# Layer 1's opening reordered around the router, with casts moved to ScalarE, the Gelu table loaded early and the setup rearranged

**Profiler page.** One profiled execution on the slowest core, in us unless ns is written; L12 is line 12 of the kernel. 1 busy time (PEld: TensorE's weight loads), 2 busy tenths in 40 slices (PEclk: granted clock), 3 DMA queues, 4 the chain that ended last, 5 costly groups with the idle time before them and its releaser, 6 DMA issues.

```text
span 1242.1 us, 30886 instructions
## 1 busy us (share of the span) xinstructions
PE 1125.1 (91%) x12848; PEld 783.9 (63%) x12848; DVE 809.2 (65%) x1902; ACT 519.7 (42%) x937; POOL 258.2 (21%) x576
## 2 busy tenths in 40 slices
PE   6499988999999999999899998999889999999877
PEld 5287744777456774668647775477745777467653
DVE  6864785558765597646875578555876559754663
ACT  4233355432553336433363334633355332643135
POOL 1202024020331104211132202402034110411113
PEclk9789999999999999999999999999999999999899
DMA  7000300003000030001200031000300003000130
GB/s 259 19 3 2 90 16 28 3 2 91 19 25 3 2 91 25 19 3 39 55 23 20 2 80 26 28 3 2 90 18 27 3 2 91 16 19 3 36 69 11
DMA packets 34651, 42.25 MB, mean 34 GB/s; under 512 B 3560, under 2 KB 29296, under 8 KB 34480
## 3 DMA queue, kind: packets, MB, share of 16 engines
q1 hardware_dynamic: 34512, 40.27, 12.2%
HBM read 25.06 MB, written 15.20 MB: 32 GB/s over the span
## 4 chain that ended last, share of the span: by engine, by line
PE 70%; DVE 15%; DMA 6%; issue 4%; ACT 4%; POOL 1%; SPq 0%; POOLq 0%; ACTq 0%; DVEq 0%
PE banks L543 13%; PE banks L527 7%; PE banks L528 7%; PE banks L529 7%; DVE mx L1515 6%; PE banks L886 5%; PE banks L751 5%; DMA KS<-scratch 4%; PE banks L536 4%; PE banks L870 3%; PE banks L730 3%; PE banks L858 2%; PE banks L773 2%; ACT big L1081 2%; PE banks L720 1%
## 5 line engine op out<-in xcount | busy, mean ns | idle before, releaser
L1515 DVE TENSOR_REDUCE mx<-banks 128x1 f32<-128x384 f32 (+3 forms) x352 | 204.4, 632 | 41.3 <-PE banks L858 39.1
L1081 ACT ACTIVATE big<-banks 128x512 f32<-128x512 f32 (+1 forms) x352 | 177.0, 560 | 110.8 <-PE banks L870 108.4
L1159 POOL TENSOR_SCALAR_AFFINE_SELECT big<-big 128x128 f32<-128x128 f32 (+2 forms) x352 | 123.2, 350 | 449.6 <-ACT big L1081 439.7
L933 ACT ACTIVATE big<-banks 128x512 f32<-128x512 f32 x192 | 114.5, 599 | 159.9 <-PE banks L529 146.5
L1141 POOL TENSOR_SCALAR_AFFINE_SELECT big<-big 64x512 f32<-64x512 f32 x128 | 83.9, 656 | 352.3 <-ACT big L1026 337.8
L858 PE MATMUL banks<-KS,QS 96*128 96x384 bf16 (+3 forms) x512 | 119.1, 303 | 0.0
L870 PE MATMUL banks<-QS,KS 98*128 98x256 bf16 (+3 forms) x512 | 112.9, 302 | 3.3 <-DMA QS<-mrows 2.4
L1062 ACT ACTIVATE act<-banks,small 128x512 f32<-128x512 f32 x64 | 44.0, 688 | 155.7 <-PE banks L529 155.7
L886 PE MATMUL banks<-big 128*32 128x512 f32 (+3 forms) x1024 | 95.7, 451 | 11.2 <-POOL big L1159 11.1
L1011 ACT ACTIVATE act<-banks 128x512 f32<-128x512 f32 x64 | 38.3, 599 | 150.1 <-PE banks L529 150.1
L1397 DVE SCALAR_TENSOR_TENSOR glu<-act,banks 128x512 f32<-128x512 f32 x64 | 43.8, 685 | 83.5 <-ACT act L1011 81.2
(11 more groups left out here) (238 smaller groups left out, 2208.1 us busy)
## 6 DMA issues: line engine op xcount, KB each, us to landing
scratch<-big SPq DMA_DIRECT2D x16, 384.0 KB, 2.6
QS<-scratch SPq DMA_DIRECT2D x32, 192.0 KB, 4.1
KS<-scratch SPq DMA_DIRECT2D x32, 192.0 KB, 5.5
scratch<-big SPq DMA_DIRECT2D x16, 256.0 KB, 2.2
xin<-in_x SPq DMA_DIRECT2D x8, 256.0 KB, 2.8
x<-in_x SPq DMA_DIRECT2D x8, 256.0 KB, 3.0
scratch<-big SPq DMA_DIRECT2D x16, 128.0 KB, 1.8
out<-hn SPq DMA_DIRECT2D x8, 256.0 KB, 2.4
```

Of the source, the lines that this page charges most:

```text
L933: scalar.activation(dst, src, ACT.Copy).then_inc(sem[done], 1)
L1081: scalar.activation(ring[:, m % RING, 0:w * k], bank(b, ("scores1", m))[:, 0:w * k], ACT.Exp)\
L1159: pool.affine_select(out=block_, in_=block_, compare_op=ALU.is_ge, fill=0.0, base=0, pattern=[[0, k], [1, P]], channel_multiplier=-1).then ...
L1515: dve.reduce_max(mx1[:, 0, t, h0:h0 + k], bank(b, ("rough1", slot))[:, 0:w * k].rearrange("p (h k) -> p h k", h=k), AX)\
```

**Old kernel.**

| | before |
|---|---|
| median of 3 runs | 1246.24 us (1238.27 to 1247.71) |
| profiled execution, its own time | 1243.81 us |
| span of the profiled execution | 1242.1 us |
| mean granted clock of TensorE | 0.973 |
| TensorE (PE) busy | 1125.1 us, 91% |
| VectorE (DVE) busy | 809.2 us, 65% |
| ScalarE (ACT) busy | 519.7 us, 42% |
| GpSimd (POOL) busy | 258.2 us, 21% |
| chain that ended last | PE 70%, DVE 15%, DMA 6%, issue 4%, ACT 4%, POOL 1% |

**Reference program.**

```python
xn = layernorm(x)                       # layer 0
# attention: rmsnorm * gamma, 16 heads of 64, segments of 64 tokens, causal,
#            16 learned memory keys and values in front of each segment
# experts: w = routing_weights(xn); h = silu(xn @ Wg[e]) * (xn @ Wu[e]); sum_e w[e] * (h @ Wd[e])
x = x + attn0(xn) + ffn0(xn)

xn = layernorm(x)                       # layer 1
q, k, v = split(xn @ w_qkv)             # 16 heads of 8, width 128
q, k = rope(q), rope(k)
att = softmax(where(causal, q @ k.T / sqrt(8), -inf))
idx = argmax(softmax(xn @ Wg + bg))     # one of 8 experts per token
h = gelu(einsum('th,ehi->tei', xn, W1) + b1)       # exact gelu
x = x + (att @ v) @ w_out + (h @ W2 + b2)[idx]
```

**Modification.** In setup:
- The routing weights of the first sequence are turned (transposed on TensorE) behind its first scores, no longer ahead of them.
- KS's first rows are cleared at the very start, and its rows of -1 are loaded by DMA; both were fills by VectorE ahead of the first glu. Layer 1's weights are staged elsewhere, and their rounding and remainders are done inside the first sequence.

In layer 0, an expert's wb product (the weights spread over partitions) follows its gate and up products.

In layer 1's opening:
- The next sequence's eight query products, which stood in one row ahead of the turn of the normed tokens (x1T), are spread: six ahead of it (0 to 5), one behind it, one behind the values product.
- The rotation products follow the router's product; the turn of the pick (the argmax one-hot) stands among them, and the values product behind.
- The rounding of the rotated parts and the f16 copies of the next sequence's queries move from VectorE to ScalarE. Query and key parts are stored in alternation, each under a semaphore of its own.
- The next sequence's rough products, their masks included, come behind the first expert instead of behind the sixth.
- A Gelu of one column loads the Gelu table behind the last tanh.
- The layer norm's bias is added by VectorE; GpSimd keeps the power alone. The next sequence's z product comes one slot later (TURN_Z 22 to 23).

```diff
-EXPERT_AT = {5: 6, 11: 7}
+EXPERT_AT = {2: 5, 5: 6, 11: 7}
-TURN_X, TURN_Z = 22, 22
+TURN_X, TURN_Z = 22, 23
-Q_FIRST = 2
+Q_FIRST, Q_SECOND, Q_THIRD = 1, 6, 7
...
+            load("minus", key_rows, "layer1")
...
 # SyncE
-                for part, first, n in Q_TERMS:
-                    sp.wait_ge(sem["rope"], up("rope", (4, 6, 7)[part]))
+                for m, (part, first, n) in enumerate(Q_TERMS):
+                    parts, at = K_TERMS[m]
+                    if m < 2:
+                        sp.wait_ge(sem["rope_cast"], up("rope_cast", 2 * m + 1))
+                    else:
+                        sp.wait_ge(sem["rope"], up("rope", 9))
...
 # TensorE, setup
-            turn_weights(first, claim_first)
-            pe.wait_ge(s_rows, 1)
-            pe.wait_ge(s_const, 5)
-            pe.wait_ge(s_split, 3)
-            pe.wait_ge(loads["layer0"], 16 * 7)
+            pe.wait_ge(s_rows, 2)
...
+                    if a == 0 and b == 0:
+                        turn_weights(up, claim)
+                        pe.wait_ge(s_const, 5)
+                        pe.wait_ge(s_split, 3)
+                        pe.wait_ge(loads["layer0"], 16 * 7)
                     expert0(4 * a)
                     expert0(4 * a + 1)
...
 # TensorE, opening of layer 1
-                    queries(up_next, claim_next, 0, range(Q_FIRST, HH))
+                    queries(up_next, claim_next, 0, range(Q_FIRST, Q_SECOND))
...
+                if more:
+                    queries(up_next, claim_next, 0, range(Q_SECOND, Q_THIRD))
                 o = claim("z1")
...
+                pe.wait_ge(sem["splits1"], up("splits1", 2))
+                for j in range(4):
+                    o = claim(("rope", j))
+                    three(o, [w[:, j, :] for w in qk1], [m[:, :] for m in xTs]).then_inc(sem["rope_in"], 1)
+                    if j == 2:
+                        turn(claim("pick"), ...)
                 o = claim("v1")
...
+                if more:
+                    queries(up_next, claim_next, 0, range(Q_THIRD, HH))
...
-                for e in range(NE):
+                hidden(0)
+                if more:
+                    rough0(up_next, claim_next, 0)
+                for e in range(1, NE):
                     if e not in EXPERT_AT.values():
                         hidden(e)
-
-                if more:
-                    rough0(up_next, claim_next, 0)
...
 # ScalarE
                     tanh0(4 * a + 3)
+                    if a:
+                        scalar.activation(warm[:, :], half[:, 0:1], ACT.Gelu)
...
+                def cast_queries(heads):
+                    if more:
+                        scalar.wait_ge(sem["rough_made"], up("rough_made", 2 * NT))
+                        for h in heads:
+                            copy(up_next, q16[:, h, :], q32[:, h, :], "q_copied", h + 1, "q16_made")
+
+                def round_part(n, j, part):
+                    copy(up, pq[:, j, part, :], tmp[:, 2 * j + part, :], "rope", (3, 6, 7, 8)[n], "rope_cast")
+
                 if more:
-                    queries(b + 1, 0, range(HH))
-
+                    queries(b + 1, 0, range(Q_SECOND))
                 copy(up, xT[:, :], bank(b, "x1T"), "x1T_made", 1, "x1T_copied")
+                if more:
+                    queries(b + 1, 0, range(Q_SECOND, Q_THIRD))
+                cast_queries(range(6))
+                round_part(0, 0, 0)
...
+                if more:
+                    queries(b + 1, 0, range(Q_THIRD, HH))
+                cast_queries(range(6, HH))
+                round_part(1, 1, 0)
+                gelu(0)
+                round_part(2, 0, 1)
+                round_part(3, 1, 1)
...
 # VectorE
-                else:
-                    remainder("w1", w1, 4)
...
-                    dve.memset(KS[0:MROW, :, :, :], 0.0).then_inc(s_minus, 1)
-                    dve.memset(KS[MROW:MROW + 2, :, :, :], -1.0).then_inc(s_minus, 1)
...
-                dve.wait_ge(sem["rough_made"], up("rough_made", 2 * NT))
                 if more:
-                    queries16(up_next, 0, range(HH))
                     maxima0(b + 1, 0)
```

More of the change, by code:

```diff
@@ L192, in claims @@
         if more:
-            q_jobs(b + 1, 0, range(Q_FIRST, HH))
+            q_jobs(b + 1, 0, range(Q_FIRST, Q_SECOND))
         add(b, "x1T", "x1T_copied", 1)
+        if more:
+            q_jobs(b + 1, 0, range(Q_SECOND, Q_THIRD))
         add(b, "z1", "route1", 1)
+        for j in range(4):
+            add(b, ("rope", j), "rope", (1, 2, 4, 5)[j])
+            if j == 2:
+                add(b, "pick", "route1", 7)
         add(b, "v1", "v1_copied", 2)
-        add(b, "pick", "route1", 7)
-        for j in range(4):
-            add(b, ("rope", j), "rope", (1, 2, 8, 9)[j])
-        for e in range(NE):
+        if more:
+            q_jobs(b + 1, 0, range(Q_THIRD, HH))
+        add(b, ("hidden", 0), "gelu_made", 1)
+        if more:
+            rough_jobs(b + 1, 0)
+        for e in range(1, NE):
             if e not in EXPERT_AT.values():
                 add(b, ("hidden", e), "gelu_made", e + 1)
-        if more:
-            rough_jobs(b + 1, 0)
         for slot in range(SLOTS):
@@ L356, in build @@
         sc = sb("sc", [P, 6, NT], F32)
+        sc1 = sb("sc1", [P, 2, NT], F32)
+        warm = sb("warm", [P, 1], F32)
         half = sb("half", [P, NT], F32)
@@ L480, in _ @@
                 load_rows0(up, 1)
-                for part, first, n in Q_TERMS:
-                    sp.wait_ge(sem["rope"], up("rope", (4, 6, 7)[part]))
-                    sp.dma_start(scratch[0, first:first + n].rearrange("m p t -> p m t"),
[L485 to L489, removed]
+                for m, (part, first, n) in enumerate(Q_TERMS):
[4 more added lines that the diff above has]
+                        sp.wait_ge(sem["rope"], up("rope", 9))
+                    sp.dma_start(scratch[0, first:first + n].rearrange("m p t -> p m t"),
+                                 pq[:, 0, part:part + 1, :].broadcast_to([P, n, S])).then_inc(sem["q_parts_stored"], 16)
+                    if m < 2:
+                        sp.wait_ge(sem["rope_cast"], up("rope_cast", 2 * m + 2))
+                    else:
+                        sp.wait_ge(sem["rope"], up("rope", 10))
+                    sp.dma_start(scratch[1, at:at + parts].rearrange("m p t -> p m t"), pq[:, 1, 0:parts, :]).then_inc(sem["k_parts_stored"], 16)
                 def load_group(g):
                     for j, dst in enumerate((QS, KS)):
+                        if g == 0:
+                            stored = ("q_parts_stored", "k_parts_stored")[j]
+                            sp.wait_ge(sem[stored], up(stored, PER[stored]))
                         sp.dma_start(dst[0:TERMS * DH1, g % LOADED, :, :],
@@ L805, in _ @@
                 if b == 0:
-                    pe.wait_ge(loads["layer1"], 16 * 4)
+                    pe.wait_ge(loads["layer1"], 16 * 5)
                     pe.wait_ge(s_split, 6)
                     pe.wait_ge(s_const, 6)
-                    pe.wait_ge(s_minus, 2)
+                if more:
+                    queries(up_next, claim_next, 0, range(Q_SECOND, Q_THIRD))
                 o = claim("z1")
@@ L814, in _ @@
                 mm.then_inc(sem["z1_made"], 1)
+                pe.wait_ge(sem["splits1"], up("splits1", 2))
+                for j in range(4):
+                    o = claim(("rope", j))
+                    three(o, [w[:, j, :] for w in qk1], [m[:, :] for m in xTs]).then_inc(sem["rope_in"], 1)
+                    if j == 2:
+                        turn(claim("pick"), lambda t: rt[:, 5:10, :, :].rearrange("p a t e -> p (a t e)")[:, NE * t:NE * t + P],
+                             lambda t: pe.wait_ge(sem["route1"], up("route1", 6)) if t == 0 else None).then_inc(sem["pick_turned"], 1)
                 o = claim("v1")
@@ L818, in _ @@
                 mm.then_inc(sem["v1_made"], 1)
[L819 to L826, removed]
+                if more:
+                    queries(up_next, claim_next, 0, range(Q_THIRD, HH))
+                pe.wait_ge(sem["route1"], up("route1", 7))
                 pe.wait_ge(sem["x1_ready"], up("x1_ready", 1))
                 add_product(ohT, b2[:, :], True, False)
+                pe.wait_ge(sem["route1"], up("route1", 8))
                 def hidden(e):
@@ L998, in _ @@
             route_exp(first)
[L999 to L1003, removed]
             for b in range(BATCH):
@@ L1032, in _ @@
                     tanh0(4 * a + 1)
+                    if a == 0 and b == 0:
+                        scalar.wait_ge(loads["w1"], 16)
+                        rounded(w1[0][:, :, :], blocks("w1", NE))
+                        scalar.wait_ge(s_clear, 1)
+                        scalar.wait_ge(loads["qk1"], 16)
+                        rounded(qk1[0][:, 0:2, :], blocks("qk1", 4)[:, 0:2, :], DH1 ** -0.5)
+                        rounded(qk1[0][:, 2:4, :], blocks("qk1", 4)[:, 2:4, :])
                     if a == 0:
@@ L1095, in _, with scales0 @@
```

(56 more changed lines are left out.)

47 lines of the change are left out of this document (23 added, 24 removed).

**Effect.** Faster: a run takes 2.7% less time than it did.

| | before | after |
|---|---|---|
| median | 1246.97 us (4 runs, 1238.27 to 1248.86) | 1211.13 us (4 runs, 1208.44 to 1217.05) |
| ratio | | 0.9732, 95% interval 0.9673 to 0.9792: faster |
| profiled execution, span | 1242.1 us | 1206.4 us |
| mean granted clock of TensorE in it | 0.973 | 0.986 |

A forecast was written before the change was run, and what follows sets the result against it. TensorE was taken to bound the kernel, busy 91% of the span. Terms 7 (setup) + 26 + 1 (opening) + 3 (z product) = 37 us off 1246, of which 35 were kept: 1211 us, range 1198 to 1230.

The forecast's parts named there:

- Setup: Start of the kernel, once: 9 us from the weights' turn, KS fill and denominator wait, less 2 us for remainders: 7 us.
- the 4.5 us of the first half: Wait ahead of the first denominators, 4.5 us, claimed to fall in the same time as the KS fill.
- the 5 us estimated: In setup, the first scores wait for their maxima rows, estimated about 5 us earlier.
- the 2 us taken off for the remainders: In setup's sum, 2 us lost as the weight remainders come back in the middle of batch 0.
- The opening: Layer 1's opening: VectorE relieved of casts, first reduction near 297.3; 3.7 us a batch, 26 us over seven batches.
- The keys: Layer 1's opening: parts stored some 5 us earlier, so first loads land before TensorE asks; contained in the opening's gain.
- The z product: Wait at L600, 5.4 us in all, shrinks by 3 us as the product moves a slot later.
- The strongest way to the other side: ScalarE late with twelve more casts, TensorE waits, clock falls; 4 us a batch lost, about 1265 us; slower: 0.02.
- The end: Opening of layer 1 in the last batch, which has no successor: 1 us gained.

**Why the prediction was right in its total and wrong in its terms.**

**The total.** 1211 us were predicted and 1211.13 measured, and faster was right. But two terms were mis-sized in opposite directions and one cause was missing, so that the total came out this close is luck.

**The main cause.** No single one: three gains of about the same size make most of the 35.7 us. Setup brought 12.2 us in the profiled execution (the first x1, the sum that ends a layer 0, at 109.8 us where it was at 122.0). In two further kernels with the same setup (the whole opening put back; the casts and the rough products put back) x1 stood at 111.5 and 112.0, so 10 to 12 us. The order of the wb product brought about 10 us (done alone in the old kernel, 9.8 us less, ratio 0.9921, 0.9897 to 0.9944). The new opening of layer 1 brought about 9 us (the changed kernel with the opening put back took 0.9806 of the old one's time, with it 0.9732), and this one is uncertain by as much as itself; in the traces it is 1.2 us a batch. They sum to 31; how the last few are shared is not settled.

**The step that was missing: wb.** The prediction's sum had no term for moving an expert's wb product (the routing weight spread over partitions) behind its gate and up products. PSUM's seven banks go round in this kernel, and TensorE asks for both denominator banks at once. Counting seven claims back in the old list, the second one is the bank of the half's first wb, which VectorE frees only with the third of its three operations (glc). The old kernel, second sequence: start, us.

```profile
211.92 0.69 DVE L1404 TENSOR_TENSOR glc<-glu,banks 128x512 f32<-128x512 f32 x1
212.71 0.43 PE L766 MATMUL banks<-ppm,epm 128*32 128x64 f32 x16 [0.64 <-issue]
```

The product starts 0.10 us after glc has ended, and so it does in all 16 halves. In the changed kernel the bank is that of the first gate, free after the first operation (195.06 + 0.69), and the product does not wait:

```profile
195.06 0.69 DVE L1444 SCALAR_TENSOR_TENSOR glu<-act,banks 128x512 f32<-128x512 f32 x1 [0.65 <-ACT act L1030]
...
196.57 0.69 DVE L1452 TENSOR_TENSOR glc<-glu,banks 128x512 f32<-128x512 f32 x1
196.88 0.43 PE L785 MATMUL banks<-ppm,epm 128*32 128x64 f32 x16
```

The old profile's list of waits said "issue" for it, 14.2 us over 16 halves: 4.5 in the first, where glc itself came late behind the fill of KS, and 0.64 or 0.65 in each of the other fifteen, 9.7 together. "Issue" is a wait for which the profile shows no releaser; here it was a claim on a bank. With wb alone moved the fifteen waits were gone and the kernel was 9.8 us shorter; with wb alone put back into the changed kernel all sixteen were back. The prediction read only the 4.5 us of the first half out of that row and left the other fifteen out.

The 7.0 us of "issue" at the line behind are another thing. They are four pauses of 1.6 to 1.9 us in the middle of 128 products between which the program neither claims nor waits, as here in the old kernel:

```profile
213.07 1.36 PE L773 MATMUL banks<-big,esel 64*32 64x64 f32 x115
...
216.06 0.34 PE L773 MATMUL banks<-big,esel 64*32 64x64 f32 x13 [1.63 <-issue]
```

The only DMA packet between 213 and 216.5 us is one of 16 KB, of the queue that the profile marks "instruction". Such a packet precedes each of these pauses in the old and in the changed kernel. That TensorE stood there for its own program fits and was not tested; nor was why the pauses fell to 2.3 us in the changed kernel.

**Setup: 7 us predicted, 12.2 measured.** The reading was right (a turn that waits 9.8 us for routing weights, and a fill of 5.2 us ahead of the first glu), the size was not. First, the scores came much earlier than the 5 us estimated: at 39.56 us, where the old kernel began its first at 49.17. They now wait for their maxima rows, as predicted.

```profile
39.56 0.64 PE L761 MATMUL banks<-QS,neg 98*64 98x512 bf16 x2 [2.01 <-DMA QS<-mrows]
```

```profile
49.17 0.64 PE L747 MATMUL banks<-QS,neg 98*64 98x512 bf16 x2
```

Second, more than the 5.2 us fill went from ahead of the first glu. In the old kernel VectorE first made the remainders of layer 1's weights (from 48.73), then cleared KS's first rows (2.62 us), then filled the rows of -1 (5.18 us from 55.25):

```profile
48.73 1.19 DVE L1337 TENSOR_TENSOR w<-KS,w 128x1024 fp32r<-128x1024 f32 x1
...
51.30 2.62 DVE L1425 MEMSET KS<- 96x3072 uint32 x1 [0.70 <-DVE qk L1422]
...
60.46 0.69 DVE L1397 SCALAR_TENSOR_TENSOR glu<-act,banks 128x512 f32<-128x512 f32 x1
```

The changed kernel's first glu:

```profile
49.51 0.65 DVE L1444 SCALAR_TENSOR_TENSOR glu<-act,banks 128x512 f32<-128x512 f32 x1
```

That is 11.0 us earlier. The first denominators were read 11.6 us earlier (65.46 to 53.90) and the first x1 12.2, so the 2 us taken off for the remainders, moved into batch 0, did not show. Third, the sum had no term for the clock: the mean granted clock up to the first x1 was 0.90 before and 0.97 after.

The two obstacles stood side by side, not one behind the other: with the fill alone put back the first x1 came 11.1 us later, with the turn alone put back 9.9. Either without the other would have brought little (12.2 less 11.1, 12.2 less 9.9), a difference worked out and not run.

**The opening: 3.7 us a batch predicted from VectorE's relief, 1 to 2 measured.** The first reduction of layer 1 did come earlier, by 4.9 us in the second sequence (28.87 us after x1 to 24.01). The failed step is that this shift would be passed on whole. By the 12th reduction it was 2.9 us (35.66 to 32.73), because between them TensorE now works off three experts in the slots where it had two, and is busy without a gap from 277 to 287 us, while VectorE waits. Before, VectorE ran eleven reductions without a pause (6.14 us from 301.06), so VectorE no longer sets the pace of that stretch. By the last reduction 1.8 us were left in the mean of seven batches. Part of the rest went into TensorE's waits for the rounded maxima, 6.2 us before and 11.6 after over the whole kernel.

**The keys.** The prediction had the parts of queries and keys stored some 5 us earlier, so that the first loads land before TensorE asks. In the second sequence the first store began 3.1 us earlier (13.83 us after x1 to 10.74) and the first load of keys 3.6 (23.26 to 19.63), and TensorE's waits for that load fell only from 11.4 to 6.3 us over the eight sequences. With the casts and the late rough products put back together the first store began at 13.50 and these waits were 16.0 us.

**The z product.** The prediction took 3 us off the wait of 5.4 ahead of the next sequence's z product, which comes a slot later; the wait is gone, and with the opening put back it was 5.4 again.

**The strongest way to the other side** (ScalarE late with its twelve casts) did not occur: six head casts ran without a gap from 261.81 to 265.03 us, between the copies that free banks and the first rounded part, and the rough products began at 269.5 without a wait. VectorE waited 0.38 and 0.46 us for rounded parts there.

**The end** (1 us predicted for the last sequence) measured 1.6 (84.4 us behind the last x1 before, 82.8 after), which is within the scatter: with the turn alone and with the fill alone put back in setup it was 83.4 and 84.9.

**The early load of the Gelu table** was not undone alone, and where it was looked for it cost nothing before. In the old kernel's second sequence the load took 1.28 us at 280.76, and ScalarE then stood idle for 5.50 us before its first Gelu at 287.55, waiting for TensorE.

The shorter chain of the layer norm is small too: from x1 to the first normed tile 3.49 us before and 3.34 after in the second sequence. It was not put back alone.

**What stays open.** Putting the old order of wb back into the changed kernel cost 1.8%, about 22 us (uncertain by 8), while doing the new order alone in the old kernel brought 9.8 (by 3). Setup and the new opening without the new order of wb are worth 0.9%, about 12 us, which is setup alone. Why the new opening should need it was not isolated. The clock may be part of it: its median was 0.982 with the order put back, 0.9875 in the changed kernel.

**What to carry to other kernels.**

Where buffers are handed out in turn, a claim waits for whoever had the buffer a full round ago: count back, and see whether the last reader of that one comes first or last in its chain; an order of claims can be worth as much as a new schedule. A wait that the profile puts down to "issue" and that recurs in every iteration with the same length (0.64 us here) deserves that count; one that comes in some iterations only, in the middle of a run of products (1.6 to 1.9 us here), was something else. When an engine is relieved at the head of a stretch, ask which engine is next there before the whole shift is counted, and when two obstacles stand beside each other, take both away or neither.

**What the runs showed of the hardware.**

**Up to half of the gain is clock.** The granted clock of the profiled runs rose from 0.973 to 0.986. Span times clock, an estimate of the span at full clock if all of it followed TensorE, is 1208.6 us before and 1189.5 after: 19 us less of the 36. The median clocks of all timed runs rose as well: 0.973 and 0.976 for the kernel before on two chips, 0.9875 after. With the order of wb put back the median was 0.982. In the opening itself, from 281.8 to 283.5 us of the old kernel, the rotation products followed each other every 0.43 us at the lower level (1.2 GHz), behind a stretch in which TensorE had waited 0.78 us for the tokens and 0.50 for the pick:

```profile
281.79 0.63 PE L528 MATMUL banks<-xTs,qk 128*128 128x512 f32 x1
282.22 0.63 PE L529 MATMUL banks<-xTs,qk 128*128 128x512 f32 x1
```

In the changed kernel's second opening they followed every 0.23:

```profile
262.79 0.39 PE L546 MATMUL banks<-xTs,qk 128*128 128x512 f32 x1
263.02 0.40 PE L547 MATMUL banks<-xTs,qk 128*128 128x512 f32 x1
```

So a wait taken away can be paid back a second time by the clock, but need not be: with wb alone moved in the old kernel about 11 us of waits for banks went, the kernel gained 9.8 and the median clock went from 0.973 to 0.976 only. The Trainium skill, "TensorE: Matmul & The Clock Gate", Terms, puts the penalty at the time at the lower clock times the missing share of the pulses. The 0.20 us that each of these products lost, nearly half its time, agree.

**Masks on GpSimd held up small operations of VectorE.** With the scores earlier, GpSimd's masks of batch 0 ran beside VectorE's routing. Changed kernel, then the same operation before:

```profile
42.63 1.45 POOL L1187 TENSOR_SCALAR_AFFINE_SELECT big<-big 64x512 f32<-64x512 f32 x2 [29.93 <-ACT big L1045]
42.66 0.67 DVE L1345 TENSOR_TENSOR rt<-rt 128x32 f32<-128x32 f32 x1
```

```profile
43.77 0.19 DVE L1299 TENSOR_TENSOR rt<-rt 128x32 f32<-128x32 f32 x1
```

Five operations took 0.53 to 0.67 us in place of 0.18 or 0.19, and each of them ended 0.03 or 0.04 us after a mask of 0.65 or 0.66 us did: from the first sum to the finished weights VectorE took 9.1 us (38.23 to 47.34) where it took 7.0 (39.34 to 46.37). This is a price of having the scores ahead of the weights, and the sum had no term for it. The Trainium skill, "SBUF — State Buffer", section "SBUF: two separate sides", says that a VectorE operation with two SBUF inputs and a GpSimd operation that reads SBUF take a shared pair of ports one after the other, whole instructions at a time; the trace agrees for this two-input operation. Four of the five have two inputs. The fifth is a cast, which has one, and it took 0.54 us where it took 0.18.
